# Turning 30 quantised weight blocks by transposing DMA instead of TensorE

## The edit

Each quantised block is turned by one transposing DMA from SBUF (`whole`) to SBUF (`result`), issued by SyncE at the head of the slot after the one in which the block was rounded. The transposes on TensorE, their PSUM tile, the evictions by ScalarE and the bf16 identity go. The store stays on ScalarE and two slots behind, but now stands after the rounding of its slot. The conversion on VectorE now waits for the transfer of the block before.

```diff
@@ -382,40 +379,26 @@
             dve.wait_ge(self.round_done, u + 1)
             if u >= 1:
 
-                dve.wait_ge(self.turn_done, self.pieces_until[u - 1])
+                dve.wait_ge(self.turned, 16 * u)
             dve.tensor_scalar(self.whole[:, 0:size, :].rearrange("p k n -> p (k n)"), raw.rearrange("p w n -> p (w n)"), ROUND, QMAX,
                               ALU.subtract, ALU.min).then_inc(self.whole_done, 1)
 
-    def turn(self, pe, slot, piece):
-        u = self.item(slot, 2)
-        if u is not None and piece < self.pieces[u]:
-            n = self.pieces_until[u] - self.pieces[u] + piece
-            pe.wait_ge(self.whole_done, u + 1)
-            if n >= 1:
-                pe.wait_ge(self.taken, n)
+    def turn(self, sp, slot):
+        u = self.item(slot, 1)
+        if u is not None:
             kind, _, _ = self.of(u)
-            size = kind["wide"] * kind["blocks"] // self.pieces[u]
-            for k in range(size):
-                ins = pe.transpose(self.turned[:, k, :], self.whole[:, piece * size + k, :], self.ident[:, :])
-            ins.then_inc(self.turn_done, 1)
-
-    def take(self, act, slot):
-        u = self.item(slot, 2)
-        if u is not None:
-            kind, row, _ = self.of(u)
-            size = kind["wide"] * kind["blocks"] // self.pieces[u]
+            size = kind["wide"] * kind["blocks"]
+            sp.wait_ge(self.whole_done, u + 1)
             if u >= 1:
 
-                act.wait_ge(self.stored, 16 * u)
-            for piece in range(self.pieces[u]):
-                act.wait_ge(self.turn_done, self.pieces_until[u] - self.pieces[u] + piece + 1)
-                act.activation(self.result[:, piece * size:(piece + 1) * size, :], self.turned[:, 0:size, :], ACT.Copy).then_inc(self.taken, 1)
+                sp.wait_ge(self.stored, 16 * u)
+            sp.dma_start_transpose(self.result[:, 0:size, :], self.whole[:, 0:size, :].rearrange("p k n -> p (k n)")).then_inc(self.turned, 16)
 
     def store(self, act, slot):
         u = self.item(slot, 2)
         if u is not None:
             kind, row, _ = self.of(u)
-            act.wait_ge(self.taken, self.pieces_until[u])
+            act.wait_ge(self.turned, 16 * (u + 1))
             act.dma_start(kind["dst"](row), self.result[:, 0:kind["wide"] * kind["blocks"], :].rearrange("p k n -> p (k n)")).then_inc(self.stored, 16)
 
 
@@ -570,15 +553,15 @@
         whole_xT = mem("a_xT", [P, KC, P], F32)
         result = [mem(f"a_result{i}", [P, D], F32) for i in range(2)]
         gain, shift = mem("a_gain", [P, D], F32), mem("a_shift", [P, D], F32)
-        ident, ident16 = mem("a_ident", [P, P], F32), mem("a_ident16", [P, P], BF16)
+        ident = mem("a_ident", [P, P], F32)
         eps, round_up = mem("a_eps", [P, 1], F32), mem("a_round_up", [P, 1], F32)
         bn = [mem(f"a_bn{n}", [P, 12], F32) for n in "xq"]
         mv = [mem(f"a_mv{n}", [P, 5], F32) for n in "xq"]
         acc = [psum(f"a_acc{i}", [P, 2, HALF]) for i in range(2)]
         turned = psum("a_turned", [P, KC, P])
-        integers = Integers(mem, psum, sem, late, kinds, items, round_up, ident16)
-
-        ident_in, ident16_in, eps_done = sem("a_ident_in"), sem("a_ident16_in"), sem("a_eps_done")
+        integers = Integers(mem, psum, sem, late, kinds, items, round_up)
+
+        ident_in, eps_done = sem("a_ident_in"), sem("a_eps_done")
         x_in = [sem(f"a_x_in{i}") for i in range(2)]
         gain_in = sem("a_gain_in")
         xn_done, turned_done, xT_copied, xT_stored = sem("a_xn_done"), sem("a_turned_done"), sem("a_xT_copied"), sem("a_xT_stored")
@@ -630,11 +613,10 @@
             load_x(1)
             splits[0].load(sp, 2)
             load_gain(0)
-            sp.dma_start(ident16[:, :], consts["ident16"]).then_inc(ident16_in, 16)
-
             sp.wait_ge(turned_done, 1)
             load_x(2)
             for g in range(SLOTS):
+                integers.turn(sp, g)
                 if g + 3 < SLOTS:
 
                     if g + 1 < TILES:
@@ -707,14 +689,13 @@
                     if g + 1 < TILES:
                         copy_xT(g + 1)
                     take_high(g + 1)
-                integers.take(act, g)
-                integers.store(act, g)
                 if g + 2 < TILES:
                     root(act, 0, g + 2)
                 chunk = w_chunk(g - 1)
                 if chunk is not None:
                     splits[chunk[0]].round(act, chunk[1], chunk[1] + 1)
                 integers.round(act, g)
+                integers.store(act, g)
                 if g == SLOTS - 1:
                     integers.store_scales(act, turned, scale_rows)
 
@@ -810,8 +791,6 @@
             pe.wait_ge(ident_in, 16)
             transpose(0)
             for g in range(SLOTS):
-                if g == 1:
-                    pe.wait_ge(ident16_in, 16)
                 c = g // TILES
                 pe.wait_ge(rest_done, g + 1)
                 if g >= 2:
@@ -826,8 +805,6 @@
                                       (w_high[c % 2][:, k, cols], w_rest[c % 2][:, k, cols]), k == 0, k == KC - 1)
                     if k == 1 and g + 1 < TILES:
                         transpose(g + 1)
-                    if k in (2, 4):
-                        integers.turn(pe, g, k // 2 - 1)
                     if g == SLOTS - 1 and k == 1:
                         integers.turn_scales(pe, turned, ident)
                 ins.then_inc(multiplied, 1)
```

More of the change, by code:

```diff
@@ L293, with __init__ @@
 class Integers:
-    def __init__(self, mem, psum, sem, late, kinds, items, round_up, ident):
-        self.kinds, self.items, self.round_up, self.ident = kinds, items, round_up, ident
+    def __init__(self, mem, psum, sem, late, kinds, items, round_up):
+        self.kinds, self.items, self.round_up = kinds, items, round_up
         self.slots = [slot for slot, _, _ in items]
@@ L308, in __init__ @@
         self.scales_sb = mem("i_scales_turned", [2 * ROWS + KC, P], F32)
-        self.turned = psum("i_turned", [P, 2 * KC, P], BF16)
         self.loaded = [sem(f"i_loaded{i}") for i in range(2)]
@@ L313, in __init__ @@
         self.round_done, self.whole_done = sem("i_round_done"), sem("i_whole_done")
-        self.turn_done, self.taken, self.stored = sem("i_turn_done"), sem("i_taken"), late.blocks_stored
-        self.pieces = [1 if kinds[kind]["wide"] * kinds[kind]["blocks"] <= 2 * KC else 2 for _, kind, _ in items]
-        self.pieces_until = list(itertools.accumulate(self.pieces))
+        self.turned, self.stored = sem("i_turned"), late.blocks_stored
     def item(self, slot, behind):
```

## The computation

```python
def fake_quant(t, axis):
    s = jnp.max(jnp.abs(t), axis=axis, keepdims=True) / QMAX
    s = jnp.maximum(s, 1e-08)
    q = jnp.clip(jnp.round(t / s), -QMAX - 1.0, QMAX) * s
    return t + jax.lax.stop_gradient(q - t)

def qlinear(x, w):
    xq = fake_quant(x, axis=-1)
    wq = fake_quant(w, axis=1)
    return jnp.einsum('bsh,oh->bso', xq, wq)
...
x = x + _L0_attn_ref(_layernorm(x, axis=-1), ...)     # qkv = x @ w_qkv.T, 1792 tokens, 1024 wide
x = x + _L0_xattn_ref(_layernorm(x, axis=-1), ctx_4096, ctx_4096, ...)
x = x + _L0_ffn_ref(_layernorm(x, axis=-1), ...)      # silu(qlinear(x, w_gate)) * qlinear(x, w_up), then w_down; 2752 inside
```

## Where the time went without the edit

| | |
|---|---|
| median of three runs | 2343.64 us (2342.97 to 2344.5) |
| the profiled execution | 2345.64 us, span 2343.9 us, mean granted TensorE clock 0.988 |
| busy share of the span | PE 97%, DVE 64%, ACT 50%, POOL 37% |
| matmuls of the projections | from 16.9 us to 522.4 us of the span |
| HBM traffic | 234.97 MB read, 112.86 MB written |

### Its profile

One profiled execution on the slowest core, in us unless ns is written; L12 is line 12 of the kernel. 1 busy time (PEld: TensorE's weight loads), 2 busy tenths in 40 slices (PEclk: granted clock), 3 DMA queues, 4 the chain that ended last, 5 costly groups with the idle time before them and its releaser, 6 DMA issues. The chain is left out here.

```text
span 2343.9 us, 44184 instructions
## 1 busy us (share of the span) xinstructions
PE 2277.3 (97%) x16157; PEld 1774.7 (76%) x16157; DVE 1489.7 (64%) x3769; ACT 1167.6 (50%) x3136; POOL 875.1 (37%) x890
## 2 busy tenths in 40 slices
PE   7999999999999999989999989999999989999998
PEld 6888888877888888869999967888788865555554
DVE  6987885326555665654333269888988856555554
ACT  3544544335556555552111169888888842222221
POOL 3566774213333333310000047656665622222221
PEclk9999999999999999999999979999999999999999
DMA  6767666574444444363333654545544474111110
GB/s 249 237 243 243 251 225 240 202 247 138 145 148 150 156 156 156 112 237 117 120 114 90 160 157 112 138 119 126 160 124 116 109 255 167 46 45 46 46 45 37
DMA packets 184951, 350.70 MB, mean 150 GB/s; under 512 B 74077, under 2 KB 121745, under 8 KB 181553
## 3 DMA queue, kind: packets, MB, share of 16 engines
q1 hardware_dynamic: 179392, 329.77, 44.4%
q10 hardware_dynamic: 5345, 18.12, 2.1%
HBM read 234.97 MB, written 112.86 MB: 148 GB/s over the span
## 5 line engine op out<-in xcount | busy, mean ns | idle before, releaser
L1699 ACT ACTIVATE x_prob<-x_prob,x_least 112x375 f32<-112x375 f32 x512 | 309.1, 607 | 45.2 <-DVE x_least L1781 43.8
L1761 POOL TENSOR_TENSOR x_prob<-x_prob,x_inverse 112x375 f32<-112x375 f32 x128 | 110.6, 864 | 538.7 <-DVE x_inverse L1786 538.7
L1781 DVE CUSTOM_DVE_ANT_0 x_prob<-x_score,x_hide 112x375 f32<-112x375 f32 x512 | 272.7, 543 | 41.8 <-issue 39.0
L1907 PEld LDWEIGHTS x_turned_p<-x_ident,x_prob 112*125 112x125 f32 x1536 | 245.1, 192 | 53.8 <-issue 12.6
L138 PE MATMUL a_acc<-a_w_high,a_x_high 128*128 128x512 f32 x672 | 267.6, 398 | 6.4 <-DVE a_w_rest L214 6.4
L962 ACT ACTIVATE s_prob<-s_biased,s_least 112x112 f32<-112x112 f32 x512 | 193.2, 379 | 154.2 <-DVE s_least L1069 151.8
L1907 PE MATMUL x_turned_p<-x_ident,x_prob 112*125 112x112 f32 x1536 | 253.5, 274 | 14.7 <-ACT x_probT L1693 8.4
L140 PE MATMUL a_acc<-a_w_high,a_x_rest 128*128 128x512 f32 x672 | 263.2, 392 | 0.0
L139 PE MATMUL a_acc<-a_w_rest,a_x_high 128*128 128x512 f32 x672 | 262.7, 391 | 0.0
L1027 POOL TENSOR_TENSOR s_scaled<-s_prob,s_inverse 112x448 f32<-112x448 f32 x128 | 136.4, 1066 | 307.4 <-PE s_turned_p L1152 254.7
L1763 POOL TENSOR_SCALAR x_prob<-x_prob,x_inverse 112x375 f32<-112x375 f32 x384 | 223.0, 597 | 0.0
(11 more groups left out here) (180 smaller groups left out, 5807.3 us busy)
## 6 DMA issues: line engine op xcount, KB each, us to landing
s_ctx<-in_ctxT SPq DMA_DIRECT2D x16, 1504.0 KB, 6.6
i_raw<-in_w_inner SPq DMA_DIRECT2D x22, 1024.0 KB, 8.0
x_q<-cross_q SPq DMA_DIRECT2D x96, 224.0 KB, 5.0
x_k<-cross_kT SPq DMA_DIRECT2D x96, 188.0 KB, 3.3
a_xin<-x_T SPq DMA_DIRECT2D x28, 512.0 KB, 4.2
cross_kT<-s_k2T SPq DMA_DIRECT2D x16, 752.0 KB
ffn_gate_up<-i_result ACTq DMA_DIRECT2D x22, 512.0 KB, 5.2
i_raw<-in_w_down SPq DMA_DIRECT2D x8, 1408.0 KB, 8.1
```

The source lines that it names most:

```text
L1699: act.activation(tile, tile, ACT.Exp, bias=least[u % RING][:, j:j + 1], scale=-1.0, accum_out=total[u % RING][:, j:j + 1]).then_inc(exp_do ...
L1781: dve.tensor_tensor_reduce(out=prob[u % RING][:, j, :], in0=score[h % SCORES][0:S, 0:S2], in1=hide[:, :], scale=-SCALE, scalar=-NEG, op0=A ...
L1907: ins = pe.transpose(turned_p[bank][0:SC, c, 0:S], prob[u % RING][:, j, c * SC:(c + 1) * SC], ident[0:S, 0:S])
```

## Measured

Slower: a run takes 2.9% more time than it did.

The kernel after takes 2412.28 us (median of 4 runs, 2409.65 to 2413.89), the kernel before 2344.07 us in the same comparison (2342.97 to 2344.67): ratio 1.0289, 95% interval 1.0276 to 1.0302. The change costs 68 us. The profiled execution has a span of 2409.5 us, against 2343.9 us before.

The account below looks back on a forecast made before the run. It took TensorE to set the projections' pace, with an added loop of waits overfilling consecutive slots. 2343.6 us + 167 (loop) - 8 (slack) - 16 (gain in slots with gaps) = 2487, given as 2490 us, range 2410 to 2650 us.

Parts of the forecast that it names:

- a loop of waits through the store: In the projections' consecutive slots: turning transfer, raw load, reduction, rounding and store must fit one 12.1 us slot, and don't.
- 24 us a slot: Consecutive slots of the projections: one turn of the waits, 18.3 us plus an estimated 5.7 us, against 12.1 us.
- the term of 167 us: Slots 11 to 19 and 21 to 29: seven slots in each stretch lengthen, 14 x (24 - 12.1) us more.
- 8 us off for slack at the start of each run: Start of each stretch of consecutive slots: pipeline slack of some 4 us, an estimate, takes 8 us off the loss.
- turning transfer, until the load's issue: SyncE's queue: the turning transfer's issue and time ahead of the load, 5.7 us, estimated from a plain 512 KB store's landing.
- raw load, until the reduction: SyncE's load of the raw block to its landing, 8.0 us of each slot.
- reduction to inverse: From the reduction to the start of rounding in the slot, 2.7 us.
- rounding: The rounding on ScalarE, counted as ahead of the store's issue in each consecutive slot, 2.4 us.
- store, until the next transfer: ScalarE's store of the turned block to its landing, which SyncE awaits before the next turning transfer, 5.2 us.
- In slots with gaps the loop fits and TensorE keeps its gain there, 16 us: Projection slots with gaps: the store is issued without a rounding ahead of it, so 19 x 0.87 us is saved.
- All 528 transposes are worth 29 us: Projections on TensorE: sixteen transposes hold its stream 0.87 us per block, so removing all saves 33 x 0.87 us.

## Afterwards

### Why the prediction was right in its direction and wrong in its size

**The main cause held: a loop of waits through the store, not the turning itself.** The change made the kernel 68 us slower, 2412.3 us against 2344.1 us, and the forecast named the reason: the change adds a loop of waits that doesn't fit into a slot. In the changed kernel SyncE may issue the turning transfer of a block only after the store of the block before has landed, and everything it issues later, the raw load above all, stands behind that wait: SyncE stood 296 us before it. With a second result buffer, which takes the wait for the last store away and leaves all 30 transposing transfers in place, the kernel took 2336.6 us instead of 2412.3 us. These 76 us are more than the whole loss of 68 us; that run also leaves out two loads of 512 KB, worth at most some 10 us by an estimate from the one wait of 9.6 us for them. Two cuts of the loop by order alone agree: with the store's issue moved back ahead of the rounding 2358.0 us, with the turning transfer moved behind the raw load 2359.2 us. With a plain transfer in the transposing one's place and all waits kept the kernel still took 2380.0 us, 36 us more than before.

**The step that failed: the length of the loop, "24 us a slot", and with it the term of 167 us.** The forecast charged fourteen consecutive slots with 24 us each instead of 12.1. VectorE clips the result of every slot, and from the clips of slots 13 and 22 to those of slots 20 and 29 these fourteen slots took 221.5 us, 15.8 us each, against 11.9 us before. The term is 14 x 3.9 = 55 us, a third of what was forecast, and the measured loss of 68 us is less than half of the forecast 146 us. The forecast's 8 us off for slack at the start of each run can't be read apart from the 55 us. The parts, forecast and read in one slot of 15.4 us:

| step of the loop | forecast | measured |
|---|---|---|
| turning transfer, until the load's issue | 5.7 | 3.0 |
| raw load, until the reduction | 8.0 | 7.0 |
| reduction to inverse | 2.7 | 2.7 |
| rounding | 2.4 | 0 |
| store, until the next transfer | 5.2 | 2.7 |

The rounding was taken into the loop because the store is written behind it. But the store has no wait on the rounding, and its issue (352.24 us) comes with the start of the rounding's first half (352.23 us), not with the end of the second (354.6 us). The store was priced by its median in the kernel before, 5.2 us; in the loop SyncE is held while it runs, and its median is 2.6 us. With the store put back ahead of the rounding it goes out right behind the raw load, and its median is 8.2 us. So a median doesn't carry over to a schedule that puts other transfers beside it. The transfer's part of 5.7 us was an estimate from a plain store's landing; but the load waits only for the turning transfer's *issue* (1.84 us) and that of the load of TensorE's next tile (1.0 us), and then lands no later than before (median 7.9 against 8.0 us).

**"In slots with gaps the loop fits and TensorE keeps its gain there, 16 us": missed.** The rest of the projections came out 10 us longer (64.8 us less 55 us), not 16 us shorter. Three of q's slots took 19 us instead of 13 to 14: SyncE issues the store of the turned input tile, x_T, behind the turning transfer, and ScalarE waited 18.2 us for it in three places. This is mostly the order in SyncE's queue and less the wait for the last store: with the second result buffer the three slots still take 16.8 to 17.5 us, and with the turning transfer moved behind the raw load 11.8 to 13.6 us. Only the last slots show the gain (137.8 us from slot 29's clip to the last, 142.1 us before).

**"All 528 transposes are worth 29 us": about right, but had only without most of the transfers' volume.** With two result buffers and one of each block's 16 or 22 pieces turned, the kernel took 2322.1 us, 22.6 us under before. It zeroes its buffers first, and its first clip comes 3.9 us later than before's (35.80 against 31.86 us): about 27 us. The page "TensorE: Matmul & The Clock Gate" of the Trainium skill, part "PE-mode transpose", gives about 275 ns for one 128x128 bf16 transpose within a kernel; as an estimate that would make 145 us of 528. The trace of before decides otherwise: sixteen take 0.87 us of the stream (207.31 to 208.18 us), 54 ns each, since one starts before the last has ended.

**A cost that the forecast did not have: the transfers' time in the DMA engines.** The packets of the 30 transposing transfers take 96 us of all 16 engines. While the loop holds the kernel the engines aren't full (the DMA share is 0.73 and 0.70 in slots 11 to 29). With two result buffers the share is 0.94, and turning whole blocks instead of one piece of each costs 14.5 us (2336.6 against 2322.1 us), 19 us if the 4.5 us by which the latter starts later are counted. The longer issues on SyncE are part of that price; the runs don't part the two. So the 68 us can be laid out as about -27 (TensorE's transposes gone), +19 (the transfers' volume) and +76 (the wait for the last store), where whatever the two dropped loads are worth stands in the first part and, with the other sign, in the last.

The lower granted clock (a mean of 0.92 and 0.91 in slots 11 to 29, from stretches at 2.4 and at 1.2 GHz, 1.00 before) did not set the pace: none of the loop's steps, which add up to the whole slot, is TensorE's, and in the slot that was read, 352 to 368 us, the clock is 1.00 throughout.

### What to carry to other kernels

Work moved from an engine to a DMA takes its waits along: whatever the issuing queue waits for now stands before everything issued behind it. Follow the new waits once round; if the way leads back to the same instruction one slot later, the slot can't be shorter than it, and it has to be added up with landing times of transfers that have beside them what the loop leaves there. A buffer that is filled by one transfer and emptied by another ties the two together. Here a second copy gave 76 us back, and a better order with one copy 54 or 53 us.

### What the runs showed of the hardware

- A transposing transfer isn't a plain one: 3.2 us of all 16 engines against 1.6 us; about 2280 packets each against 139 (68,400 and 4,176 more than before, for 30 transfers); a median issue of 1.9 us (1.3 to 3.8) against 0.47 us; and 4.3 us from issue to landing against 3.2 us, both medians. The page "Advanced Engine Details and Errata" of the Trainium skill, section "X-Bar Transpose (TRN2)", says that "TRN2 transpose DMAs are as fast as regular DMAs"; these runs do not bear that out for transfers of 512 and 704 KB from SBUF to SBUF.
- The issue of a transposing transfer took longer where the DMA engines were full. With two result buffers one held SyncE's queue for 5.5 us, with a DMA share of 1.0 over that time, while its neighbour took 1.7 us at a share of 0.32:

```profile
322.45 1.70 SPq L396 DMA_TRANSPOSE i_result<-i_whole  x1
...
330.07 5.48 SPq L396 DMA_TRANSPOSE i_result<-i_whole  x1
```

- A DMA that ScalarE issues, with no semaphore to tie them, doesn't wait for the instructions ahead of it to end: the store went out at 352.24 us, when the first of the two ACTIVATEs ahead of it had just started (352.23) and before the second did (353.38).
